# Second attention: the causal mask added by TensorE, one row maximum for both heads of a pair

## The diff under test

The second attention takes over the score loop of the base class `Attention` (shown above with the kernel): a bfloat16 matmul of the identity with the mask, 256 columns wide, opens each head's bank by writing the mask onto the two diagonal tiles, and the score products add to it. The queries keep their sign, and the exponential is that of the base class, without a scale. VectorE takes the maximum of a tile of queries for both heads in one instruction, two in all for a pair, after the second head's scores. The wide mask `mask_neg` and its preparation by GpSimd go.

```diff
@@ prepare
-            for buf in (m.ident, m.ident16, m.mask, m.mask_neg):
+            for buf in (m.ident, m.ident16, m.mask):
                 nc.gpsimd.memset(buf[:], 0.0).then_inc(zeroed, 1)
-            pool.wait_ge(zeroed, 4)
+            pool.wait_ge(zeroed, 3)
...
-            nc.gpsimd.affine_select(out=m.mask_neg[:], in_=m.mask_neg[:], compare_op=ALU.is_ge, fill=-NEG,
-                                    base=PART, pattern=[[-1, SEQ]], channel_multiplier=1)
...
-            nc.scalar.activation(m.rope_t[:], w_bank(0), ACT.Copy, scale=-1.0)
+            nc.scalar.activation(m.rope_t[:], w_bank(0), ACT.Copy)
@@ AttentionB
-    def pe_scores(self, pe, it, p, P):
-        nc, m = self.m.nc, self.m
-        wait(pe, self.qt_ready, P + 1)
-        self.pe_wait_keys(pe, it, p)
-        for h in range(2):
-            wait(pe, self.exp_done, 2 * P - 1 + h)
-            for t in range(NTT):
-                lo, width = t * PART, (t + 1) * PART
-                at = h * SEQ + t * PART
-                q = lambda part: self.qt[:, p, part, at:at + PART]
-                last = three(nc, m.s_ps[:, h, lo:lo + width], q(0), q(1), self.keys(it, 0, width),
-                             self.keys(it, 1, width), True, True)
-            last.then_inc(self.s_full, 1)
+    def pe_score(self, out, it, p, h, t, width):
+        at = h * SEQ + t * PART
+        q = lambda part: self.qt[:, p, part, at:at + PART]
+        return three(self.m.nc, out, q(0), q(1), self.keys(it, 0, width), self.keys(it, 1, width), False,
+                     True, skip=True)
 
     def dve_max(self, dve, p, P):
         nc, m = self.m.nc, self.m
         wait(dve, self.exp_done, 2 * P - 2)
-        for h in range(2):
-            wait(dve, self.s_full, 2 * P + 1 + h)
-            for t in range(NTT):
-                lo, width = t * PART, (t + 1) * PART
-                row = m.s_ps[:, h, lo:lo + width]
-                last = nc.vector.tensor_tensor_reduce(
-                    row, row, m.mask_neg[:, SEQ - width:SEQ], 1.0, -NEG, ALU.add, ALU.min,
-                    accum_out=self.negmax[:, p % 2, t, h:h + 1])
-            last.then_inc(self.max_ready, 1)
...
-                last = nc.scalar.activation(self.prob[:, p, h, lo:lo + width],
-                                            m.s_ps[:, h, lo:lo + width], ACT.Exp,
-                                            bias=self.negmax[:, p % 2, t, h:h + 1], scale=-1.0,
-                                            accum_out=self.sums[:, p, k:k + 1])
-            last.then_inc(self.exp_done, 1)
+        wait(dve, self.s_full, 2 * P + 2)
+        for t in range(NTT):
+            lo, width = t * PART, (t + 1) * PART
+            last = nc.vector.tensor_reduce(self.negmax[:, p % 2, t, :], m.s_ps[:, :, lo:lo + width], AX,
+                                           ALU.max, negate=True)
+        last.then_inc(self.max_ready, 2)
```

More of the change, by code:

```diff
@@ L2144, in program @@
         m.rope = m.sb("rope_sb", [PART, 4, NTT, DH])
-        m.mask_neg = m.sb("mask_neg", [PART, SEQ])
         m.rope_t = m.sb("rope_t", [PART, 2, SEQ])
```

## The computation

```python
x = L0_attn_x                                   # (4, 256, 256)
x = x + _layernorm(_L0_attn_ref(_layernorm(x), ...))
x = x + _layernorm(_L0_ffn_ref(_layernorm(x), ...))

# in _L0_ffn_ref: 32 query heads of 128 on 4 key and value heads
q = _rope(q, pos)
k = _rope(k, pos)
scores = jnp.einsum('bqhd,bkhd->bhqk', q, k) / jnp.sqrt(jnp.float32(HD))
causal = jnp.tril(jnp.ones((S, S), dtype=bool))
scores = jnp.where(causal[None, None], scores, jnp.float32(-1000000000.0))
attn = jax.nn.softmax(scores, axis=-1)
o = jnp.einsum('bhqk,bkhd->bqhd', attn, v).reshape(B, S, NH * HD) @ Wo
```

## Where the time went without the edit

| what | us |
|---|---|
| time before, median of 3 | 948.74 (947.99 to 953.07) |
| profiled execution: time, span | 950.87, 948.8 |
| whole span: PE, DVE, ACT, POOL busy | 867.5, 616.5, 570.5, 455.9 |
| stretch 256 to 640 us (384 us): PE busy | 366.33 |
| the same: DVE, ACT, POOL busy | 295.82, 259.95, 260.73 |
| the same: granted clock of TensorE | 1.00 |

### Profiler output for the unedited kernel

One profiled execution on the slowest core, in us unless ns is written; L12 is line 12 of the kernel. 1 busy time (PEld: TensorE's weight loads), 2 busy tenths in 40 slices (PEclk: granted clock), 3 DMA queues, 4 the chain that ended last, 5 costly groups with the idle time before them and its releaser, 6 DMA issues. The chain is left out here.

```text
span 948.8 us, 18792 instructions
## 1 busy us (share of the span) xinstructions
PE 867.5 (91%) x6108; PEld 802.1 (85%) x6108; DVE 616.5 (65%) x1620; ACT 570.5 (60%) x1570; POOL 455.9 (48%) x486
## 2 busy tenths in 40 slices
PE   5799998767999999999999999978999999999994
PEld 4699897657999998999899999867888888888884
DVE  5456667647787787778777777755444544544546
ACT  6788888656766766667666667654333333433333
POOL 3743334357867766777776777720222222221221
PEclk9799999978999999999999999997999999999998
DMA  7001000131114111421111111200433333333321
GB/s 234 1 1 46 22 23 1 59 93 39 35 46 142 38 45 35 114 66 46 34 46 35 46 45 36 51 1 18 144 116 116 114 98 115 101 114 116 112 82 45
DMA packets 50246, 63.34 MB, mean 67 GB/s; under 512 B 5728, under 2 KB 36064, under 8 KB 50176
## 3 DMA queue, kind: packets, MB, share of 16 engines
q1 hardware_dynamic: 49088, 61.41, 22.2%
q10 hardware_dynamic: 1088, 1.05, 0.3%
HBM read 41.86 MB, written 1.18 MB: 45 GB/s over the span
## 5 line engine op out<-in xcount | busy, mean ns | idle before, releaser
L639 POOL TENSOR_TENSOR b_prob<-b_prob,b_rsum 128x256 f32<-128x256 f32 (+1 forms) x128 | 104.7, 839 | 108.3 <-DVE b_rsum L621 108.3
L73 PE MATMUL banks<-act_t,b_w 128*128 128x256 f32 (+1 forms) x392 | 129.3, 330 | 3.9 <-DVE b_work L1194 2.8
L74 PE MATMUL banks<-act_t,b_w 128*128 128x256 f32 (+1 forms) x392 | 127.2, 324 | 0.0
L75 PE MATMUL banks<-act_t,b_w 128*128 128x256 f32 (+1 forms) x392 | 127.0, 324 | 0.0
L1955 ACT ACTIVATE moe_hid<-banks 128x512 fp32r<-128x512 f32 x66 | 39.5, 598 | 124.1 <-DVE banks L2046 124.1
L1355 ACT ACTIVATE b_prob<-banks,b_negmax 128x128 f32<-128x128 f32 (+1 forms) x256 | 103.6, 416 | 13.3 <-DVE b_negmax L1342 12.9
L2039 DVE TENSOR_TENSOR moe_gated<-banks,moe_share 128x512 f32<-128x512 f32 x66 | 45.6, 691 | 85.0 <-PE banks L75 80.9
L1211 ACT ACTIVATE b_qt<-b_work 128x512 fp32r<-128x512 f32 x64 | 40.5, 632 | 97.5 <-POOL b_work L1206 97.5
L639 POOL TENSOR_TENSOR a_prob<-a_prob,a_rsum 128x256 f32<-128x256 f32 x64 | 52.0, 834 | 82.2 <-DVE a_rsum L621 82.2
L1206 POOL TENSOR_TENSOR b_work<-b_work 128x512 f32<-128x512 f32 x64 | 86.7, 1355 | 9.2
L1202 POOL TENSOR_TENSOR b_work<-b_work,rope_t 128x512 f32<-128x512 f32 x64 | 84.2, 1315 | 8.2 <-DMA b_work<-b_work 8.2
(11 more groups left out here) (237 smaller groups left out, 3026.0 us busy)
## 6 DMA issues: line engine op xcount, KB each, us to landing
b_work<-b_work SPq DMA_DIRECT2D x128, 128.0 KB, 2.3
moe_share<-gates SPq DMA_DIRECT2D x32, 512.0 KB, 3.6
b_w_raw<-in_b_wq SPq DMA_DIRECT2D x4, 1024.0 KB, 5.5
b_w_raw<-in_b_wo SPq DMA_DIRECT2D x4, 1024.0 KB, 9.6
a_src_t<-act_t SPq DMA_DIRECT2D x5, 512.0 KB, 2.9
moe_w_raw<-in_wg SPq DMA_DIRECT2D x16, 128.0 KB, 2.2
moe_w_raw<-in_wu SPq DMA_DIRECT2D x16, 128.0 KB, 2.3
moe_w_raw<-in_wd SPq DMA_DIRECT2D x16, 128.0 KB, 2.3
```

The source lines that it names most:

```text
L73: nc.tensor.matmul(out, w_lo, m_hi, start=start, stop=False, skip_group_check=skip)
L74: nc.tensor.matmul(out, w_hi, m_lo, start=False, stop=False, skip_group_check=skip)
L75: return nc.tensor.matmul(out, w_hi, m_hi, start=False, stop=stop, skip_group_check=skip)
L639: last = self.m.nc.gpsimd.tensor_tensor(rows, rows, rsum[:, :, t:t + 1].to_broadcast([PART, 2, width]), ALU.mult)
```

## Forecast, written ahead of the run

The prediction took TensorE to bound the stage, busy 366.33 of 384 us. It summed 948.7 + 14.5 for the masks - 1 for shorter waits = 962 us, with a range of 955 to 969 us.

## On the chip

Slower: a run takes 0.64% more time than it did.

| what | before | after |
|---|---|---|
| time, median of 20 runs each (lowest to highest) | 948.26 us (945.86 to 953.22) | 954.31 us (952.02 to 956.81) |
| ratio to before, 95% interval | | 1.0064 (1.0054 to 1.0074) |
| profiled execution: time, span | 950.87, 948.8 | 953.56, 951.6 |
| 256 to 640 us: PE, DVE busy | 366.33, 295.82 | 374.66, 272.08 |

The change makes the kernel slower by 6.05 us, 0.64%; 962 us and a range from 955 us had been forecast. One execution scatters by more than the difference of the two spans: the profiled execution of before lies 2.6 us above its median. So the medians give the size and the traces the place.

What follows compares the result with a forecast made beforehand.

Steps and rivals of the forecast that it cites:

- The price of the masks: TensorE, second attention: two added mask matmuls at about 0.113 us each, 0.227 us a pair, 14.5 us for 64 pairs.
- all of it adds to the time, less 1 us: TensorE's order, second attention: the masks' 14.5 us lengthen the time in full, except 1 us returned from shorter waits.
- its 12.9 us of waits: TensorE, 256 to 640 us: 7.3 us waiting for rotated keys and 5.6 us for VectorE's lower part of the outputs.
- VectorE's relief: VectorE, second attention: one maximum replaces four additions with minimum, about 0.26 us cheaper for this tile of a pair.
- The strongest way to the other side: Rival: VectorE's relief removes all 12.9 us of TensorE's waits, masks fill them, about 950 us; no chance of its own.
- Both lie off TensorE's path: Maxima waiting for the second head's scores and the later first exponential cost TensorE nothing, two slots before transposes need the probabilities.

## Afterwards

### Why the prediction was wrong

**The price of the masks was right.** The prediction read 0.113 us for a mask from the first attention, 14.5 us for 64 pairs. In the second attention a slot of TensorE (its work from one pair's scores to the next) without a wait grew from 6.64 to 6.87 us, 0.235 us for two masks, 15 us for 64 pairs. In the three units of four slots from pair 48 to 59, where the profile shows next to no idle time, a unit grew from 25.52 to 26.49 us, 0.97 us. That this is so near to four times 0.235 is in part chance: with the masks alone such a unit took 26.32 us, and with the masks and one maximum for each head 26.29, so about 0.8 us are the masks and 0.2 us the wide maximum. Some wait for the keys stood even here, since with VectorE's reciprocal taken earlier such a unit of the kernel before took 25.38 us.

**The step that failed: that all of it adds to the time, less 1 us.** The prediction took TensorE as the bound throughout because it was busy 366 of 384 us, and counted 1 us back from its 12.9 us of waits. In the ten units from pair 8 to 47, in which VectorE and ScalarE also split weights, TensorE did not set the pace. These units took 26.89 us before, against 25.52 us for TensorE's same work later, so 13.7 us of waiting lay in them, and there the change cost 0.8 us instead of 9.4. So 8.6 of the 15 us came back, not 1, which leaves 6.4 us, close to the measured 6.05. Main cause: the masks' time went into a wait that TensorE already had, for the rotated keys. With the masks' matmuls alone, on zeros, and VectorE as before, the kernel took 953.51 us, ratio 1.0059 (1.0031 to 1.0087) against 1.0064 for the whole change, and the wait for keys fell from 7.3 to 1.6 us. A second mask matmul for each head brought 961.62 us, 7.3 above the changed kernel, again less than its price of 13.4 us.

**The return was put down to the wrong part of the change.** The prediction allowed the waits to shrink only through VectorE's relief. VectorE's maximum over both heads without any mask took 948.07 us, ratio 1.0002 (0.9989 to 1.0015): no gain in sum, and the wait for keys only fell from 7.3 to 5.3 us. The waits shrink mainly because each slot of TensorE is longer, which leaves the keys, made by ScalarE, VectorE and GpSimd meanwhile, that much more time. What VectorE's cheaper work is worth without its later start stays open: with the masks on TensorE, the step from VectorE's own additions to one maximum for each head went from 953.51 to 951.02 us, and the intervals of the two, 1.0031 to 1.0087 and 1.0019 to 1.0049, overlap.

**The strongest way to the other side was nearly the right mechanism with the wrong motor.** It had the masks fill all 12.9 us of the waits, at 950 us, by VectorE's relief. The measured 954.31 us lies between this and 962. Of the 12.9 us, 5.6 us of waiting for outputs stood behind the last scores and were still 5.6 us with the masks.

**The waits were read too small where they mattered.** Only the 7.3 us for keys lay in the units. A second wait stands there at the next scores, which the profile of the kernel before puts down to "issue" (256 to 640 us):

```profile
PE banks L73 <- issue: 3.0, 9, 0.3
```

It belongs to the keys too: at 279.90 us, for one, these scores start 0.11 us after VectorE has finished the keys' lower part (279.38 + 0.41). In the ten units TensorE stood idle for 10.4 of 268.92 us, while their length shows 13.7 us. The profile counts the other 3.3 us as busy and does not show where they went.

**What makes the keys late.** VectorE's split of the next weights, 1.96 us for a quarter, is most of it. With this split cut to 16 columns for the last two key heads, the eight units from pair 16 to 47 fell by 7.9 us in the kernel before, where 11 us would have brought them down to the length of the last three; the kernel before took 939.28 us and the changed one 947.95. So the change then cost 8.7 us, and its price in these eight units rose from 0.8 to 4.5 us. Taking VectorE's reciprocal ahead of a wait for ScalarE and GpSimd removed a smaller part, 3.6 us, ratio 0.9965 (0.9945 to 0.9986). What the rest is, ScalarE's own part of the split among it, stays open.

**"Both lie off TensorE's path" failed too, by a smaller size.** The prediction saw that the maxima would wait for the second head's scores and put this off the path. With one maximum for each head instead the kernel took 951.02 us, 1.0034 (1.0019 to 1.0049) against 1.0064 (1.0054 to 1.0074) for the change. VectorE was cheaper, 1.02 us against 1.38 for a pair, but started later, so the exponentials started later; behind them, on the same ScalarE, stands the copy of the next unit's keys, and the next unit's scores started 0.11 us after these keys were finished. In units without a split this is 26.49 against 26.29 us; the units make up 1.8 us of the difference, and where the rest lies isn't located.

**What stays open in the size.** From the first pair's scores to the last pair's the two profiled executions differ by 3.7 us (413.75 and 417.47 us, from and to the last score product of the first head), the medians by 6.05. The execution of before was 2.6 us above its median, and where it lost that isn't located.

The Trainium skill says in "Perfetto Trace Analysis", section "Identifying the Most-Contended Engine", that the busy share of matmuls is a poor measure of how close TensorE is to its limit. This case agrees, if by little: in the ten units the busy time left 10.4 us of 268.92 free, and the length of the units showed 13.7. The Trainium skill says in "Perfetto Trace Analysis", section "Optimizing Scalar/DVE Operations", that splitting VectorE's instructions may let work finish sooner where VectorE isn't saturated but causes gaps on other engines. This case agrees: VectorE was busy 272 of 384 us, and two maxima for each head beat the wide ones by about 2.8 us.

### What to carry to other kernels

Before pricing work added to the busiest engine, measure the period of the repeated unit, and compare units that differ in side work: where a unit is longer than the same work elsewhere (26.89 against 25.52 us), added work can go into the difference (here 0.94 us a unit cost 0.08), and the other units pay. Look up where each wait lies as well: idle rows showed 10.4 us in these units where their length showed 13.7, and 5.6 us elsewhere that the added work could not reach. The price of added work holds only while that room is there: with most of VectorE's weight split cut, the same change cost 8.7 us instead of 6.05. An instruction that is cheaper because it covers two pieces of work also waits for both; look at what stands behind its consumer on the next engine before calling that wait harmless.

### What the runs showed of the hardware beyond what was expected

A bfloat16 mask matmul of 256 columns, in the middle of full-precision products, cost TensorE 0.105 to 0.12 us (a slot without a wait grew by 0.235 us for the first two and by 0.21 us for the next two), about the 0.12 us at which its neighbours of 256 columns follow one another. GpSimd's normalising of a pair took 1.61 us in the kernel before, at 277.70 us, and 2.07 us in the kernel with VectorE's order changed, at 276.12 us, where it starts beside VectorE's query subtraction; whether that neighbour is the reason wasn't tried.
